# Taking -I into the triangle: two TensorE products replaced by one GpSimd subtraction in a gated delta-rule layer

## The chip, the cores and the metric

One core of a Trainium2 chip runs the whole kernel. The metric is the device time in microseconds, as a median of runs.

## The reference, cut to what matters

The layer is a gated delta-rule attention (2 sequences of 2048 tokens, width 256, 16 value heads of 128x128 state) followed by a sparse feed-forward part. The part that matters here is the recurrence:

```python
def step(state, inp):
    q_t, k_t, v_t, g_t, b_t = inp
    state = state * jnp.exp(g_t)[..., None, None]
    kv_mem = jnp.einsum('bhk,bhkv->bhv', k_t, state)
    delta = (v_t - kv_mem) * b_t[..., None]
    state = state + k_t[..., None] * delta[:, :, None, :]
    out = jnp.einsum('bhk,bhkv->bhv', q_t, state)
    return (state, out)
_, outs = lax.scan(step, state0, (qt, kt, vt, gt, bt))
```

The kernel computes it in chunks of 128 tokens. Inside a chunk the deltas solve a triangular system with the matrix I + L, where L is strictly triangular, so each head needs an inverse of a 128x128 unit triangle.

## The kernel before

The work is cut into 32 chunks of 128 tokens and 4 groups of 4 heads: 128 items, run as a software pipeline in which one pass of the loop holds projections of the item three ahead (a), the front of the item two ahead (f), the inversion of the next item (v) and the state update of the present one (w). GpSimd makes the triangle Ln = -L of item f and computes the inverses of its 16x16 diagonal blocks on 32 partitions; the triangle goes to DRAM, the blocks are read back, and the block inverses go out and come back as Xi and XiT. One pass later TensorE merges them in three levels (16 to 32 to 64 to 128): at each it forms Q = Ln^T times the inverse, VectorE masks Q, and two more products give the next inverse. At the first level a product of identities first puts I in bQ, and the level's mask has ones on the diagonal too. At the end one Newton step corrects the inverse: four exact float32 products with Ln and one product with -I make the residual in bQ, to which VectorE adds I. TensorE and the other engines run their own streams in fixed program order and meet at semaphores.

Of the kernel before, what the change touches and what calls it, by code (L numbers as in the profile page):

```python
# [32 lines left out]
F32 = mybir.dt.float32  # L33
F32R = mybir.dt.float32r
BF16 = mybir.dt.bfloat16
ALU = mybir.AluOpType
# [3 lines left out]
P = 128  # L40
# [4 lines left out]
GH = HV // GROUPS  # L45
# [20 lines left out]
C_LEVEL = C_KQ + 2 * P  # L66
# [3 lines left out]
def constants(chunks, chunks_of_batch):  # L70

    r = np.arange(P)
    f = np.zeros((P, C_KEEP + 3 * chunks + 4), np.float32)
    f[:, C_IDENT:C_IDENT + P] = np.eye(P)
    f[:, C_TRI:C_TRI + P] = r[:, None] <= r[None, :]
    f[:, C_ONES:C_ONES + P] = 1.0
    f[:, C_KQ:C_KQ + P] = 1.0
    f[:, C_KQ + P:C_KQ + 2 * P] = -(r[:, None] < r[None, :]).astype(np.float32)
    for n in range(LEVELS):
        b = r >> (LO + n)  # L80
        f[:, C_LEVEL + n * P:C_LEVEL + (n + 1) * P] = (b[:, None] % 2 == 1) & (b[None, :] == b[:, None] - 1)
    f[:, C_LEVEL:C_LEVEL + P] += np.eye(P)
    last = np.arange(chunks) % chunks_of_batch == chunks_of_batch - 1
    f[:, C_KEEP:C_KEEP + chunks] = ~last
    f[:, C_KEEP + chunks:C_KEEP + 2 * chunks] = OFF * last
    f[:, C_KEEP + 2 * chunks:C_KEEP + 3 * chunks] = -1.0 * last
    c = C_KEEP + 3 * chunks
    f[:, c] = L2_EPS
    for n in range(3):
        f[n, c + 1 + n] = 1.0  # L90
    h = np.zeros((P, 14 * P), np.float32)
    h[:, 0:P] = np.eye(P)
    h[:, P:5 * P] = np.tile(OFF * (r[:, None] > r[None, :]), (1, GH))
    for n in range(GH):
        for part in range(3):
            h[2 * GH * part + n, (5 + n) * P:(6 + n) * P] = 1.0
            h[2 * GH * part + GH + n, (9 + n) * P:(10 + n) * P] = 1.0
    h[0:3, 13 * P:14 * P] = 1.0
    return f, h


def layer_kernel(nc, x, wqkv, conv, wz, wba, rows, cols, wout, shared1, wlat, shared2, wup, rw, rw2,
# [6 lines left out]
    with ctx:  # L109
        def sb(name, shape, dt=F32):  # L110
            return ctx.enter_context(nc.sbuf_tensor(name, shape, dt))

        def psum(name):
            return ctx.enter_context(nc.psum_tensor(name, [P, 512], F32))
# [15 lines left out]
        Cf = sb("Cf", [P, constf.shape[1]])  # L130
        Ch = sb("Ch", [P, 14 * P], BF16)
        IdR = sb("IdR", [P, GH, P], F32R)
        NegR = sb("NegR", [P, P], F32R)
        Zf = sb("Zf", [P, HV * P])
        BabS = sb("BabS", [P, 2, 2 * HV])
        ident = Cf[:, C_IDENT:C_IDENT + P]
        tri = Cf[:, C_TRI:C_TRI + P]
        ones = Cf[:, C_ONES:C_ONES + P]
        identb = Ch[:, 0:P]
# [45 lines left out]
        Ln = sb("Ln", [P, 2, GH, P])  # L185
        LnR = sb("LnR", [P, GH, P], F32R)
# [3 lines left out]
        XiT = sb("XiT", [P, GH, P], F32R)  # L190
# [53 lines left out]
        bQ, bX, bXT, bF0, bF1, bB, bS, bD = [psum(n) for n in ("bQ", "bX", "bXT", "bF0", "bF1", "bB", "bS", "bD")]  # L244

        def heads(bank):
            return bank[:, :].rearrange("p (h n) -> p h n", n=P)


        BASE_STEPS = 2 + sum(2 * (3 if n == 1 else BASE // (2 << n) + n) for n in range(1, LO))  # L250
# [3 lines left out]
            q_full=LEVELS + 1, xt_full=LEVELS, x_full=LEVELS - 1, xr_full=1, c_full=1,  # L254
# [6 lines left out]
            bk_done=1, tails_done=2, convqk_done=TAPS, convv_done=TAPS, sse_done=1, epq_done=1, kkq_done=1, hg_done=4, parts_done=5,  # L261
            q_done=LEVELS + 1, tt_done=1, r_done=2, o_done=2, s_done=2, so_done=1, vv_done=1, core_done=1, acc_done=1,

            h_done=5, neg_done=1, at_done=1, kd_done=2, base_done=BASE_STEPS,

            ln_out=16, lc_in=16, xs_out=32, xs_seen=1, xb_in=32,
        )
# [11 lines left out]
        sem = {k: ctx.enter_context(nc.semaphore(k)) for k in count}  # L279
# [14 lines left out]
        def at(name, w, k=None):  # L294

            each = (per_item if name in per_item else per_chunk)[name]
            t, g = w if name in per_item else (w, 0)
            k = each if k is None else k
            assert 1 <= k <= each, name
            return (t + 1) * count[name] + g * each + k  # L300

        def ahead(w, n):

            t, g = w
            return t + (g + n) // GROUPS, (g + n) % GROUPS
# [62 lines left out]
        LOADS = [(whole(d), src) for d, src in (  # L368
            (Norm, cols), (Wout, wout), (Sh1, shared1), (Wlat, wlat), (Sh2, shared2), (Rw, rw), (Rw2, rw2))]
        LOADS += [(Wup[0:LAT, :], wup)]  # L370
        SETUP = 15
        block = ctx.enter_context(nc.Block())


# [77 lines left out]
        def _(pe):  # L452
            mm = nc.tensor.matmul
# [80 lines left out]
            def invert_q(v, n, front=None):  # L534
                if n == 0:
                    if front:
                        pe.wait_ge(sem["ex_done"], at("ex_done", ahead(v, 1)))
                    else:
                        pe.wait_ge(sem["q_done"], at("q_done", ahead(v, -1)))
                    pe.wait_ge(sem["xb_in"], at("xb_in", v))  # L540
                    mm(bQ[:, :], identb, identb.unsqueeze(1).to_broadcast([P, GH, P]), start=True, stop=True)
                    pe.wait_ge(sem["lnr_done"], at("lnr_done", v))
                else:
                    pe.wait_ge(sem["xt_done"], at("xt_done", v, n))
                    pe.wait_ge(sem["q_done"], at("q_done", v, n))
                for h in range(GH):
                    last = mm(heads(bQ)[:, h, :], LnR[:, h, :], XiT[:, h, :], start=(n > 0), stop=True,  # L547
                                  skip_group_check=True)
                last.then_inc(sem["q_full"], 1)

            def invert_xt(v, n, front=None):
# [27 lines left out]

            def residual(v):  # L580
                g = v[1]
                pe.wait_ge(sem["neg_done"], at("neg_done", v))
                for h in range(GH):
                    mm(heads(bQ)[:, h, :], Ln[:, g % 2, h, :], XiT[:, h, :].bitcast(F32), start=(h == 0), stop=False,
                       skip_group_check=True)
                mm(bQ[:, :], NegR[:, :], XiT[:, :, :], start=False, stop=True, skip_group_check=True)\
                    .then_inc(sem["q_full"], 1)

            def correct(v):
                pe.wait_ge(sem["xi_done"], at("xi_done", v))  # L590
# [153 lines left out]
            def item(w, stages):  # L744
# [36 lines left out]
                if invert:  # L781
                    invert_q(v, 0, front)
# [13 lines left out]
                if invert:  # L796
                    invert_q(v, 1)
# [40 lines left out]

            pe.wait_ge(setup, SETUP)
            pe.wait_ge(early, 16 * len(EARLY))  # L840
# [4 lines left out]
        def _(act):  # L845
# [9 lines left out]
            op(Rows[:, 0:HV], Rows[:, 0:HV], ACT.Exp).then_inc(alog_exp, 1)  # L855
            act.wait_ge(setup, SETUP)
            act.wait_ge(early, 16 * len(EARLY))
# [70 lines left out]
                op(Ex[:, :, :], heads(bQ), ACT.Exp).then_inc(sem["ex_done"], 1)  # L928

            def rounded_l(f):  # L930
                act.wait_ge(sem["neg_done"], at("neg_done", f))
                act.wait_ge(sem["q_full"], at("q_full", ahead(f, -1), LEVELS))
                op(LnR[:, :, :], Ln[:, f[1] % 2, :, :], ACT.Copy).then_inc(sem["lnr_done"], 1)

# [171 lines left out]
        def _(dve):  # L1106
            tt, ts, stt = nc.vector.tensor_tensor, nc.vector.tensor_scalar, nc.vector.scalar_tensor_tensor
            done = [0]

            def link(ins):  # L1110
                done[0] += 1
                ins.then_inc(setup, 1)
                dve.wait_ge(setup, done[0])
# [15 lines left out]
            stage = Gz[:, :, :, :].rearrange("p a b c -> p (a b c)")[:, 0:14 * P]  # L1129
            link(nc.vector.tensor_copy(Ch[:, :], stage))  # L1130
            link(nc.vector.tensor_copy(IdR[:, :, :], ident.unsqueeze(1).to_broadcast([P, GH, P])))
            link(ts(NegR[:, :], ident, -1.0, None, ALU.mult))

            link(tt(BabS[:, 0, :], BabS[:, 0, :], BabS[:, 1, :], ALU.add))
            dve.wait_ge(alog_exp, 1)
            link(ts(Rows[:, 0:HV], Rows[:, 0:HV], -1.0, None, ALU.mult))
            assert done[0] == SETUP, done[0]

# [338 lines left out]
        def _(pool):  # L1477
            tt = nc.gpsimd.tensor_tensor
            pool.wait_ge(setup, SETUP)

# [6 lines left out]
            def attention(f):  # L1487
                decayed(AT[:, f[1], :, :], 0).then_inc(sem["at_done"], 1)
# [43 lines left out]
            def minus_l(f):  # L1532
# [4 lines left out]
                pool.wait_ge(sem["lnr_done"], at("lnr_done", ahead(f, -2)))  # L1537
                decayed(Ln[:, f[1] % 2, :, :], 1).then_inc(sem["neg_done"], 1)

            def decay_keys(w):  # L1540
                t, g = w
                for p in range(2):
                    pool.wait_ge(sem["ds_full"], at("ds_full", ahead(w, -1), p + 1))
                    pool.wait_ge(sem["kn_done"], at("kn_done", w))
                    pool.wait_ge(sem["sc_done"], at("sc_done", w))
                    tt(Kd[:, p, :, :], Kn[:, g, p:p + 1, :].to_broadcast([P, 2, P]),
                       Sc[:, g, GH + 2 * p:GH + 2 * p + 2].unsqueeze(2).to_broadcast([P, 2, P]), ALU.mult)\
                        .then_inc(sem["kd_done"], 1)
# [62 lines left out]
            def item(w, stages):  # L1611
                t, g = w
                a, f, v, u = ahead(w, 3), ahead(w, 2), ahead(w, 1), ahead(w, -1)
                new, front, invert, state, post, e, c = [s in stages for s in "afispec"]
                if front:
                    exponents(f)
                if new:
                    before_first(a)
                if state:
                    decay_keys(w)  # L1620
                if front:
                    minus_l(f)
                    attention(f)
                    base_inverse(f)

            run(pool, item)
# [54 lines left out]
```

## Time and profile before

| what | before |
|---|---|
| time, median of 3 runs | 3361.04 us (3360.9 to 3364.18) |
| span of the profiled execution | 3361.6 us |
| TensorE matmul busy | 3184.6 us (95%), 23968 instructions |
| TensorE weight load busy | 2828.4 us (84%) |
| VectorE busy | 2731.3 us (81%) |
| ScalarE busy | 2411.1 us (72%) |
| GpSimd busy | 2147.3 us (64%), 5380 instructions |
| chain that ended last | TensorE 66%, ScalarE 14%, VectorE 5%, GpSimd 5%, issue 5%, DMA 4% |

The span is that of one profiled execution; it lies within the three timed runs. The chain is followed back from the last instruction, at each step to whatever released it. A matmul's own duration contains its passage through the pipeline, so consecutive matmuls overlap, while a piece of the chain holds only the time that it adds.

### The profile page before, as it was taken

How to read it: one execution, taken by the hardware profiler on the slowest of the kernel's cores; microseconds unless marked ns; L12 is line 12 of the kernel's file. 1: busy time of each engine (PE TensorE's matmuls, PEld its weight loads, DVE VectorE, ACT ScalarE, POOL GpSimd, SP SyncE). 2: the span in 40 equal slices, each digit the busy share in tenths (PEclk: the TensorE clock that was granted, in tenths of full speed). 3: DMA queues.
4: the chain of work that ended last, by engine and by line, in shares of the span. 5: the costliest groups of instructions: out<-in, count | busy, mean ns of one | idle time of the engine just before them, and what ended most of it. 6: DMA issues, size and time to landing. Idle time of an engine off the chain costs nothing.

```text
span 3361.6 us, 77100 instructions
## 1 busy us (share of the span) xinstructions
PE 3184.6 (95%) x23968; PEld 2828.4 (84%) x23968; DVE 2731.3 (81%) x8720; ACT 2411.1 (72%) x5922; POOL 2147.3 (64%) x5380
## 2 busy tenths in 40 slices
PE   4999999999999999999999999999999999999996
PEld 3888888888888888888888888888888888888885
DVE  4788888888888888888888888888888888888874
ACT  3777777777777777777777777777777777777762
POOL 3766666666666666666666666666666666666660
PEclk8999999999999999999999999999999999999997
DMA  4111111111111111111111111111111111111110
GB/s 182 43 40 38 44 40 35 45 41 38 39 45 35 39 47 38 36 45 38 38 45 41 36 37 46 38 39 47 37 35 45 41 38 42 43 35 39 47 36 11
DMA packets 424113, 144.75 MB, mean 43 GB/s; under 512 B 211168, under 2 KB 421664, under 8 KB 423200
## 3 DMA queue, kind: packets, MB, share of 16 engines
q1 hardware_dynamic: 423712, 139.83, 15.9%
q8 instruction: 200, 3.28, 0.4%
q14 instruction: 201, 1.65, 0.2%
HBM read 93.11 MB, written 46.66 MB: 42 GB/s over the span
## 4 chain that ended last, share of the span: by engine, by line
PE 66%; ACT 14%; DVE 5%; issue 5%; POOL 5%; DMA 4%; SPq 0%; ACTq 0%; DVEq 0%; POOLq 0%
PE bF L474 8%; PE bB L648 6%; PE bQ L547 5%; ACT L850 4%; PE bXT L560 4%; PE bB L733 3%; PE bB L720 3%; PE bS L615 3%; PE bD L630 3%; PE bS L623 3%; PE bF L485 3%; PE bS L607 3%; PE bF L487 3%; PE bD L608 2%; PE bX L570 2%
## 5 line engine op out<-in xcount | busy, mean ns | idle before, releaser
L1151 DVE SCALAR_TENSOR_TENSOR Y<-bF,Cv,Y 128x127 f32<-128x127 f32 (+2 forms) x3072 | 852.2, 339 | 8.3 <-ACT Y L867 3.4
L474 PE MATMUL bF<-XnT,Wqkv 128*128 128x128 f32 x4096 | 530.9, 277 | 0.5 <-ACT XnT L986 0.5
L474 PEld LDWEIGHTS bF<-XnT,Wqkv 128*128 128x128 f32 x4096 | 504.4, 193 | 9.3 <-issue 1.8
L867 ACT ACTIVATE Y<-bF,Cv 128x128 f32<-128x128 f32 x1024 | 383.4, 455 | 102.5 <-PE bF L474 102.5
L937 ACT ACTIVATE XiT<-bXT 128x512 fp32r<-128x512 f32 x384 | 229.0, 596 | 298.0 <-PE bXT L560 293.4
L1590 POOL TENSOR_TENSOR Tp<-Tp 32x64 f32<-32x64 f32 (+2 forms) x768 | 362.1, 472 | 60.2
L1194 DVE TENSOR_TENSOR Qi<-bQ,Cf 128x512 fp32r<-128x512 f32 x384 | 262.8, 684 | 98.1 <-PE bQ L547 97.0
L850 ACT ACT_TABLE_LOAD x257 | 329.7, 1283 | 5.4 <-PEq L1674 0.7
L560 PEld LDWEIGHTS bXT<-Qi,Xi 128*128 128x128 f32 x1536 | 221.8, 191 | 118.0 <-issue 88.8
L560 PE MATMUL bXT<-Qi,Xi 128*128 128x128 f32 x1536 | 298.7, 317 | 14.3 <-DVE Qi L1194 2.5
L1583 POOL TENSOR_TENSOR Tp<-Yb,Tm 32x64 f32<-32x64 f32 (+1 forms) x384 | 276.0, 719 | 30.1
L1583 POOL TENSOR_TENSOR Tp<-Cb,Yb 32x64 f32<-32x64 f32 (+1 forms) x384 | 274.6, 715 | 30.1
L1598 POOL TENSOR_TENSOR Yb<-Cb,Cf 32x8 fp32r<-32x8 f32 x128 | 25.9, 202 | 402.1 <-DMA Cb<-DL 402.1
L547 PE MATMUL bQ<-XiT,LnR 128*128 128x128 f32 x1536 | 264.2, 295 | 19.6 <-ACT XiT L937 19.5
L547 PEld LDWEIGHTS bQ<-XiT,LnR 128*128 128x128 f32 x1536 | 211.6, 191 | 41.1 <-ACT XiT L937 29.1
L648 PE MATMUL bB<-Wout,CoT 128*128 128x256 f32 x1024 | 244.2, 382 | 0.9 <-ACT CoT L973 0.8
L1484 POOL TENSOR_TENSOR Ln<-Ex,KKQ 128x512 f32<-128x512 f32 x128 | 163.1, 1274 | 125.6 <-issue 121.7
L944 ACT ACTIVATE Xi<-bX 128x512 fp32r<-128x512 f32 x384 | 228.4, 595 | 3.6 <-PE bX L577 2.3
L1517 POOL TENSOR_TENSOR HG<-LnbG,Lnk 128x4 f32<-128x4 f32 x128 | 29.2, 228 | 295.5 <-ACT Lnk L900 295.4
L648 PEld LDWEIGHTS bB<-Wout,CoT 128*128 128x128 f32 x1024 | 185.9, 192 | 21.6 <-ACT CoT L973 1.2
L615 PE MATMUL bS<-R,Tt 128*128 128x128 f32 x1024 | 165.9, 285 | 9.9 <-DVE Tt L1210 9.9
L1020 ACT ACTIVATE Rl<-bB 128x512 f32<-128x512 f32 x124 | 74.1, 597 | 139.0 <-PE bF L721 139.0
(234 smaller groups left out, 9269.8 us busy)
## 6 DMA issues: line engine op xcount, KB each, us to landing
DL<-Ln SPq DMA_DIRECT2D x128, 256.0 KB, 2.2
XiT<-DX SPq DMA_DIRECT2D x128, 256.0 KB, 2.8
Xi<-DX SPq DMA_DIRECT2D x128, 256.0 KB, 3.2
DX<-Yb SPq DMA_DIRECT2D x256, 32.0 KB, 1.9
Xf<-x SPq DMA_DIRECT2D x32, 128.0 KB, 3.1
Wqkv<-wqkv SPq DMA_DIRECT2D x4, 1024.0 KB, 17.0
Cb<-DL SPq DMA_DIRECT2D x128, 32.0 KB, 1.9
Xr<-x SPq DMA_DIRECT2D x32, 128.0 KB, 3.3
```

Of the source, the lines that this page charges most:

```text
L474: last = mm(bank[:, i, :], Wqkv[:, k, c:c + P], XnT[:, k, :], start=(k == 0), stop=(k == KT - 1))
L547: last = mm(heads(bQ)[:, h, :], LnR[:, h, :], XiT[:, h, :], start=(n > 0), stop=True, skip_group_check=True)
L560: last = mm(heads(bXT)[:, h, :], Xi[:, h, :], Qi[:, h, :], start=(n == 0 and h == 0), stop=True, skip_group_check=True)
L615: last = mm(heads(bS)[:, i, :], Tt[:, 2 * p + i, :], R[:, i, :], start=True, stop=True)
L648: last = mm(bB[:, 0:HID], CoT[:, h, :], Wout[:, g * GH + h, :], start=(h == 0), stop=(h == GH - 1))
L850: nc.scalar.add_instruction(mybir.InstLoadActFuncSet(name=nc.get_next_instruction_name(), act_func_set_id=TABLES[name], engine=mybir.Engin ...
L867: last = op(Y[:, tile, :], bank[:, i, :], ACT.Identity, scale=c[:, TAPS - 1:TAPS], bias=c[:, TAPS:TAPS + 1])
L937: op(XiT[:, :, :], heads(bXT), ACT.Copy).then_inc(sem["xt_done"], 1)
L1151: last = stt(y, bank[:, i, 0:P - shift], Cv[:, g * TILES + tile, n:n + 1], y, ALU.mult, ALU.add)
L1194: tt(Qi[:, :, :], heads(bQ), level, ALU.mult).then_inc(sem["q_done"], 1)
L1583: then(tt(view(Tp[:, :], p * m ** 3, [[m * m, m], [m, m], [1, m]]), pair(left, p), pair(right, p), ALU.mult))
L1590: then(tt(lo, lo, hi, ALU.add))
```

## The change

GpSimd gets one more operation per item, `minus_one`, which subtracts the identity from each head's triangle in place, once the plain triangle has been stored to DRAM. ScalarE's rounded copy LnR and TensorE's residual wait for it. With Ln - I in place of Ln, the two products that supplied the identity parts (L541 and L586) are gone; the first level's mask has -1 on its diagonal.

```diff
-    f[:, C_LEVEL:C_LEVEL + P] += np.eye(P)
+    f[:, C_LEVEL:C_LEVEL + P] -= np.eye(P)
...
                     pe.wait_ge(sem["xb_in"], at("xb_in", v))
-                    mm(bQ[:, :], identb, identb.unsqueeze(1).to_broadcast([P, GH, P]), start=True, stop=True)
                     pe.wait_ge(sem["lnr_done"], at("lnr_done", v))
...
                 for h in range(GH):
-                    last = mm(heads(bQ)[:, h, :], LnR[:, h, :], XiT[:, h, :], start=(n > 0), stop=True,
-                                  skip_group_check=True)
+                    last = mm(heads(bQ)[:, h, :], LnR[:, h, :], XiT[:, h, :], start=True, stop=True)
...
             def residual(v):
                 g = v[1]
-                pe.wait_ge(sem["neg_done"], at("neg_done", v))
+                pe.wait_ge(sem["lni_done"], at("lni_done", v))
                 for h in range(GH):
-                    mm(heads(bQ)[:, h, :], Ln[:, g % 2, h, :], XiT[:, h, :].bitcast(F32), start=(h == 0), stop=False,
-                       skip_group_check=True)
-                mm(bQ[:, :], NegR[:, :], XiT[:, :, :], start=False, stop=True, skip_group_check=True)\
-                    .then_inc(sem["q_full"], 1)
+                    last = mm(heads(bQ)[:, h, :], Ln[:, g % 2, h, :], XiT[:, h, :].bitcast(F32), start=True, stop=True)
+                last.then_inc(sem["q_full"], 1)
...
             def rounded_l(f):
-                act.wait_ge(sem["neg_done"], at("neg_done", f))
+                act.wait_ge(sem["lni_done"], at("lni_done", f))
...
+            def minus_one(f):
+                pool.wait_ge(sem["neg_done"], at("neg_done", f))
+                pool.wait_ge(sem["ln_out"], at("ln_out", f))
+                tt(Ln[:, f[1] % 2, :, :], Ln[:, f[1] % 2, :, :], ident.unsqueeze(1).to_broadcast([P, GH, P]), ALU.subtract)\
+                    .then_inc(sem["lni_done"], 1)
...
                 if front:
                     minus_l(f)
                     attention(f)
+                    minus_one(f)
                     base_inverse(f)
```

## Rows read from the trace of the kernel before

**Rows 1.** Groups, TensorE: operation, count | busy us, mean ns | idle us before <-releasers

```profile
L541 PE MATMUL bQ<-Ch 128*128 128x512 bf16 x128 | 48.5, 379 | 9.3 <-DMA Xi<-DX 9.2
```

**Rows 2.** Chain of waits, 1690 to 1760 us: start us, us, what

```profile
1691.03 0.22 PE bQ L541
...
1716.87 2.17 DMA DL<-Ln
...
1719.05 2.58 DMA Cb<-DL
...
1741.34 0.38 PE bQ L541
...
1756.37 0.23 PE bQ L586
```

**Rows 3.** Costliest groups of the page, two GpSimd lines.

```profile
L1598 POOL TENSOR_TENSOR Yb<-Cb,Cf 32x8 fp32r<-32x8 f32 x128 | 25.9, 202 | 402.1 <-DMA Cb<-DL 402.1
...
L1484 POOL TENSOR_TENSOR Ln<-Ex,KKQ 128x512 f32<-128x512 f32 x128 | 163.1, 1274 | 125.6 <-issue 121.7
```

More of the change, by code:

```diff
@@ L132, in layer_kernel @@
         IdR = sb("IdR", [P, GH, P], F32R)
-        NegR = sb("NegR", [P, P], F32R)
         Zf = sb("Zf", [P, HV * P])
@@ L262, in layer_kernel @@
             q_done=LEVELS + 1, tt_done=1, r_done=2, o_done=2, s_done=2, so_done=1, vv_done=1, core_done=1, acc_done=1,
-            h_done=5, neg_done=1, at_done=1, kd_done=2, base_done=BASE_STEPS,
+            h_done=5, neg_done=1, lni_done=1, at_done=1, kd_done=2, base_done=BASE_STEPS,
             ln_out=16, lc_in=16, xs_out=32, xs_seen=1, xb_in=32,
@@ L370, in layer_kernel @@
         LOADS += [(Wup[0:LAT, :], wup)]
-        SETUP = 15
+        SETUP = 14
         block = ctx.enter_context(nc.Block())
@@ L1131, in _ @@
             link(nc.vector.tensor_copy(IdR[:, :, :], ident.unsqueeze(1).to_broadcast([P, GH, P])))
-            link(ts(NegR[:, :], ident, -1.0, None, ALU.mult))
             link(tt(BabS[:, 0, :], BabS[:, 0, :], BabS[:, 1, :], ALU.add))
```

## The prediction

> The kernel is bound by TensorE almost all the way (95% of the span busy), so the two removed products per item count where the chain of waits runs through TensorE. The chain charges the identity product 0.22 us and the -1 product 0.23 us [rows 2]. There are 128 items [rows 1], so the most that can come off is 128 x 0.45 = 57.6 us, which would be 3303 us.
>
> Not all of it lies on the path. In the stretch from 1690 to 1760 us the chain leaves TensorE once in four items: it goes through ScalarE, GpSimd's triangle, the store and load of the triangle (landing 1719.04 and 1721.63) and the base inverse, and comes back to TensorE only at 1741.34, at the identity product [rows 2]. There the identity product still goes away, but the -1 products of that item and of the one before it do not count. TensorE waited for the blocks' load 11 times of 128, 9.2 us in all [rows 1], so that side chain is tight but mostly not last. I count all 128 identity products (28 us) and between two and three of four -1 products (15 to 22 us): 43 to 50 us. I take a little off because a shorter TensorE stream meets ScalarE and the side chain more often: about 44 us.
>
> What is added is a GpSimd subtraction of 128x512, priced by its neighbour at 1.27 us [rows 3]. GpSimd can start it when the triangle's store has landed (1719.04) and must be free when the blocks' load lands (1721.63), 2.6 us later [rows 2]; it is idle there, 402.1 us over 128 items [rows 3]. So it fits and delays nothing.
>
> The strongest way to the other side: the subtraction does hold up the base inverse by its full 1.27 us, and the side chain, already tight, then ends last in every fourth item; 32 x 1.27 = 41 us lost against 44 gained, and if it binds in half of the items, 81 us lost, about 3398 us.
>
> I predict 3317 us, range 3300 to 3342; faster by over 0.2% 0.91, within 0.2% 0.05, slower 0.04.

## The result, and the profile after

| what | before | after |
|---|---|---|
| time, median of 7 runs | 3360.9 us (3359.87 to 3364.18) | 3352.03 us (3346.56 to 3358.29) |
| ratio after/before | | 0.9973, 95% interval 0.9963 to 0.9983 |
| span of the profiled execution | 3361.6 us | 3354.6 us |
| TensorE matmul busy | 3184.6 us (95%) | 3132.4 us (93%) |
| VectorE busy | 2731.3 us (81%) | 2745.2 us (82%) |
| GpSimd busy | 2147.3 us (64%) | 2302.6 us (69%) |

The change made the kernel faster by 9 us, not by 44. The profiled execution after is one of the slower of the seven (3356.77 us), so the two spans differ by 7.0 us only. By the table TensorE's busy time fell by 3184.6 - 3132.4 = 52.2 us, and its idle time rose by 45.2 us. A part of this is not real: the trace after lacks the 128 records of one product that both kernels run (L527 before), and the idle time ahead of the product behind it rose from 0.0 to 7.4 us in their place. TensorE's groups (line engine op, out<-in, count | busy us, mean ns | idle us before <- releaser), two lines before and one after:

```profile
L529 PE MATMUL bQ<-PartsT,Ch 128*128 128x128 bf16 x512 | 49.7, 220 | 0.0
...
L527 PE MATMUL bQ<-Ch 128*128 128x512 bf16 x128 | 48.8, 381 | 0.0
```

```profile
L528 PE MATMUL bQ<-PartsT,Ch 128*128 128x128 bf16 x512 | 50.0, 220 | 7.4 <-issue 0.8
```

So TensorE's idle time rose by about 45.2 - 7.4 = 37.8 us, and its busy time fell by some 45 us. That is most of the 57.6 us that the prediction had as the most, and nearly all of it came back as idle time. The page's chain of waits shows the same. Before, its shares were TensorE 66%, VectorE 5%; after, VectorE has 15%:

```profile
PE 61%; ACT 16%; DVE 15%; issue 6%; POOL 1%; DMA 1%; SPq 0%; ACTq 0%; DVEq 0%; POOLq 0%
```

Where TensorE's idle time went is read from its list of waits (what waited <- what it waited for: us in total, times, longest us). Before:

```profile
PE bX L593 <- ACT Xi L944: 8.6, 32, 1.3
...
PE bXT L560 <- DVE Qi L1194: 2.5, 4, 0.9
```

After, where L560 has become L557 and L593 has become L588:

```profile
PE bXT L557 <- DVE Qi L1188: 34.0, 94, 1.4
...
PE bX L588 <- ACT Xi L939: 22.9, 65, 1.3
```

The list of waits shows the first wait 31.5 us longer and the second 14.3 us. How much idle time was added is read from all idle time ahead of the same groups. Before:

```profile
L560 PE MATMUL bXT<-Qi,Xi 128*128 128x128 f32 x1536 | 298.7, 317 | 14.3 <-DVE Qi L1194 2.5
...
L593 PE MATMUL bX<-Xi,Qi 128*128 128x128 f32 x512 | 83.8, 286 | 9.3 <-ACT Xi L944 8.6 <-DVE Qi L1196 0.2
```

After, with a third group that had no idle time before:

```profile
L557 PE MATMUL bXT<-Qi,Xi 128*128 128x128 f32 x1536 | 299.5, 318 | 34.0 <-DVE Qi L1188 34.0
...
L588 PE MATMUL bX<-Xi,Qi 128*128 128x128 f32 x512 | 83.5, 285 | 22.9 <-ACT Xi L939 22.9
...
L662 PE MATMUL bB<-Gl,Cf 128*128 128x16 f32 x64 | 11.5, 255 | 4.2 <-ACT HnT L997 4.0
```

The first grew by 19.7 us: 11.8 of its 14.3 us before were idle time too, only put down to no engine. The second grew by 13.6 us and the third by 4.2 us, together 37.5 of the 37.8 us. The first and the third stand behind the removed identity product (VectorE's masked Qi of the first merging level, and a ScalarE copy that a small product needs), the second behind the removed -1 product (ScalarE's copy of Xi, needed by the correction).

TensorE's granted clock does not explain the missing gain. It was 1.00, the upper of its two levels (2.4 GHz), in every stretch of 4 us from 300 to 3200 us, before and after. The means of the two profiled executions, 0.989 and 0.987, differ by 0.002, which is 7 us of the span at the most (an estimate).

The timeline shows how the first wait arises (start us, us, engine line op, tiles, [idle before <- releaser]). Before, from the product L630, whose result VectorE's update of the state S reads, to the first level's product L560:

```profile
1714.90 0.61 PE L630 MATMUL bD<-Z,Kd 128*128 128x128 f32 x4
...
1715.55 0.60 DVE L1234 SCALAR_TENSOR_TENSOR S<-S,Sc,bD 128x128 f32<-128x128 f32 x2
...
1716.07 1.10 DVE L1151 SCALAR_TENSOR_TENSOR Y<-bF,Cv,Y 128x125 f32<-128x125 f32 x4
...
1716.24 0.38 PE L541 MATMUL bQ<-Ch 128*128 128x512 bf16 x1
...
1717.09 0.22 DVE L1165 SCALAR_TENSOR_TENSOR Tails<-bF,Cf,Bk 128x12 f32<-128x12 f32 x1
...
1717.23 0.68 DVE L1194 TENSOR_TENSOR Qi<-bQ,Cf 128x512 fp32r<-128x512 f32 x1
1717.33 0.59 PE L608 MATMUL bD<-S,QK 128*128 128x256 f32 x2
...
1718.05 0.63 PE L560 MATMUL bXT<-Qi,Xi 128*128 128x128 f32 x4
```

The same stretch after:

```profile
1711.96 0.61 PE L625 MATMUL bD<-Z,Kd 128*128 128x128 f32 x4
...
1712.61 0.61 DVE L1228 SCALAR_TENSOR_TENSOR S<-S,Sc,bD 128x128 f32<-128x128 f32 x2
...
1713.14 1.10 DVE L1145 SCALAR_TENSOR_TENSOR Y<-bF,Cv,Y 128x125 f32<-128x125 f32 x4
...
1714.16 0.22 DVE L1159 SCALAR_TENSOR_TENSOR Tails<-bF,Cf,Bk 128x12 f32<-128x12 f32 x1
1714.19 0.59 PE L603 MATMUL bD<-S,QK 128*128 128x256 f32 x2
1714.30 0.68 DVE L1188 TENSOR_TENSOR Qi<-bQ,Cf 128x512 fp32r<-128x512 f32 x1
...
1715.12 0.63 PE L557 MATMUL bXT<-Qi,Xi 128*128 128x128 f32 x4 [0.34 <-DVE Qi L1188]
```

Before, TensorE's last product ahead of the level (L608) ended at 1717.92 and VectorE's Qi at 1717.91: a tie. After, TensorE ends at 1714.78, VectorE at 1714.98. In both cases the level's product starts 0.14 us after the end of Qi (1718.05 and 1715.12), so already before TensorE had nothing in hand against VectorE. VectorE goes from one operation to the next without idle time here. From the first product to the level's product it is 3.15 us before and 3.16 us after. The identity product is gone from the stretch and the stretch is as long as it was.

GpSimd's added subtraction is where it was expected. Its own group, and that of the first step behind it, which had 402.1 us of idle time [rows 3] (line engine op, out<-in, count | busy us, mean ns | idle us before <- releaser):

```profile
L1537 POOL TENSOR_TENSOR Ln<-Ln,Cf 128x512 f32<-128x512 f32 x128 | 163.1, 1274 | 145.1 <-DMA DL<-Ln 145.1
...
L1598 POOL TENSOR_TENSOR Yb<-Cb,Cf 32x8 fp32r<-32x8 f32 x128 | 25.7, 201 | 91.3 <-DMA Cb<-DL 91.3
```

But one small VectorE operation became longer, from 354 to 459 ns in the mean. The group before and after:

```profile
L1175 DVE TENSOR_TENSOR Y<-Y,Hd 128x12 f32<-128x12 f32 x256 | 90.6, 354 | 0.3 <-issue 0.3
```

```profile
L1169 DVE TENSOR_TENSOR Y<-Y,Hd 128x12 f32<-128x12 f32 x256 | 117.5, 459 | 0.3 <-issue 0.3
```

The timeline after shows one such case: an operation whose median is 0.17 us takes 1.26 us while the subtraction runs, and both end within 0.03 us of each other.

```profile
1740.56 1.27 POOL L1537 TENSOR_TENSOR Ln<-Ln,Cf 128x512 f32<-128x512 f32 x1 [1.08 <-DMA DL<-Ln]
1740.60 1.26 DVE L1169 TENSOR_TENSOR Y<-Y,Hd 128x12 f32<-128x12 f32 x1
```

That makes two theories. A: the freed TensorE time fell into waits for VectorE and ScalarE whose chains were as long as TensorE's before. B: the products were worth their 43 to 50 us, and the subtraction, by holding VectorE's addition, took most of it back.

### The profile page after: what moved, and what is told of

Same layout as the page of the kernel before. It is cut to its first block, busy times and chain, and to the rows that moved or that the text cites. A ratio compares the mean times of both kernels' runs of the same rounds, so it can differ in the third digit from the quotient of the medians.

```text
span 3354.6 us, 76716 instructions
## 1 busy us (share of the span) xinstructions
PE 3132.4 (93%) x23584; PEld 2790.1 (83%) x23712; DVE 2745.2 (82%) x8719; ACT 2408.8 (72%) x5922; POOL 2302.6 (69%) x5508
## 4 chain that ended last, share of the span: by engine, by line
PE 61%; ACT 16%; DVE 15%; issue 6%; POOL 1%; DMA 1%; SPq 0%; ACTq 0%; DVEq 0%; POOLq 0%
PE bB L643 7%; PE bF L473 6%; DVE Y L1145 6%; ACT L845 5%; PE bXT L557 4%; PE bQ L545 4%; PE bB L728 3%; PE bB L715 3%; PE bS L610 3%; PE bS L618 3%; PE bF L484 3%; PE bD L625 3%; PE bF L486 3%; PE bX L567 2%; PE bQ L581 2%
## 5 line engine op out<-in xcount | busy, mean ns | idle before, releaser
L557 PEld LDWEIGHTS bXT<-Qi,Xi 128*128 128x128 f32 x1536 | 222.4, 192 | 137.7 <-issue 107.5
L557 PE MATMUL bXT<-Qi,Xi 128*128 128x128 f32 x1536 | 299.5, 318 | 34.0 <-DVE Qi L1188 34.0
L545 PE MATMUL bQ<-XiT,LnR 128*128 128x128 f32 x1536 | 252.0, 287 | 29.1 <-ACT XiT L932 19.7
L1537 POOL TENSOR_TENSOR Ln<-Ln,Cf 128x512 f32<-128x512 f32 x128 | 163.1, 1274 | 145.1 <-DMA DL<-Ln 145.1
L545 PEld LDWEIGHTS bQ<-XiT,LnR 128*128 128x128 f32 x1536 | 203.0, 192 | 48.3 <-ACT XiT L932 29.2
```

What stands on the lines that cost most here:

```text
L557: last = mm(heads(bXT)[:, h, :], Xi[:, h, :], Qi[:, h, :], start=(n == 0 and h == 0), stop=True, skip_group_check=True)
```

## The experiments

All were timed beside the kernel before on the same chip, and ratios are to it. On the same scale the change has 0.9973 (0.9963 to 0.9983).

**The subtraction alone.** The kernel before with both products, and GpSimd's operation (here of zeros) with its waits.

```diff
+            def minus_one(f):
+                pool.wait_ge(sem["neg_done"], at("neg_done", f))
+                pool.wait_ge(sem["ln_out"], at("ln_out", f))
+                tt(Ln[:, f[1] % 2, :, :], Ln[:, f[1] % 2, :, :], Nil[:, :].unsqueeze(1).to_broadcast([P, GH, P]), ALU.subtract)\
+                    .then_inc(sem["lni_done"], 1)
```

> The kernel before, with both products kept, plus GpSimd's extra 128x512 subtraction (of zeros) in the same place and with the same waits. Theory A (the freed TensorE time is taken by waits for VectorE and ScalarE that were there all along; the subtraction costs nearly nothing): 3358 to 3366 us against about 3361, with VectorE's addition of Hd to Y longer (354 ns mean becomes about 460) but in idle time. Theory B (the removal would give the full 43 to 50 us, and the subtraction takes most of it back, by holding VectorE's addition of Hd to Y and what follows it): 3390 to 3400 us.

Measured: 3367.03 us against 3365.16, ratio 1.0009 (0.9998 to 1.0019): about 3 us, at most 6, and no difference is within the interval. VectorE's addition did get longer, and it cost next to nothing:

```profile
L1177 DVE TENSOR_TENSOR Y<-Y,Hd 128x12 f32<-128x12 f32 x256 | 112.9, 441 | 0.3 <-issue 0.3
```

**The products alone gone.** The changed kernel without the subtraction, whose identity parts are left out of the computation; what waited for the subtraction waits for the plain triangle again.

```diff
-                    minus_one(f)
```

> The changed kernel without the subtraction on GpSimd, its waiters going back to the plain triangle; the identity parts are left out of the computation. Theory A: the gain stays small without the subtraction too, 3343 to 3352 us, and TensorE still waits some 30 us for the first level's masked Qi. Theory B: 3311 to 3320 us.

Measured: 3353.82 us against 3365.16, ratio 0.9964 (0.9951 to 0.9976), or 12 us; in microseconds it is 2 us above the range that theory A gave, since the kernel before took 3365 here. The addition is back at 363 ns, and the wait is still there, so B falls. This trace has all records of TensorE: against the kernel before it is busy 3184.6 - 3137.4 = 47.2 us less and idle 38.6 us longer, in a span of 3353.0 us.

```profile
PE bXT L557 <- DVE Qi L1188: 33.3, 95, 0.9
```

**The identity product back**, as a product of zeros, in the changed kernel.

```diff
+                    mm(bQ[:, :], Nilb[:, :], identb.unsqueeze(1).to_broadcast([P, GH, P]), start=True, stop=True)
```

> The changed kernel with a 128x512 bfloat16 product of zeros back where the identity product was. Theory A: the product fills the time in which TensorE would wait for Qi, so it costs only 0 to 8 us, 3350 to 3360 us, and the wait for Qi falls from 34.0 us to below 5. Theory B (each product counts its 0.22 us): 28 us, 3378 to 3382 us.

Measured: 3354.22 us against 3365.16, ratio 0.9970 (0.9959 to 0.9982). With 128 products more the kernel takes what the changed one takes, as far as these intervals of 0.1% (4 us) to each side can tell. This trace too has all records, so it is set beside the other complete one, of the run without the subtraction: TensorE is busy 3160.8 - 3137.4 = 23.4 us longer and idle 191.6 us instead of 215.6, 24.0 us less. The listed wait for Qi is back at its value before:

```profile
PE bXT L560 <- DVE Qi L1192: 2.7, 4, 0.9
```

**The -1 product back**, as a product of zeros, in the changed kernel.

```diff
+                mm(bQ[:, :], NilR[:, :], XiT[:, :, :], start=False, stop=True, skip_group_check=True)\
+                    .then_inc(sem["q_full"], 1)
```

> The changed kernel with a 128x512 product of zeros back in the residual, where the product with -1 was. Theory A: that product was on TensorE's path only in about half of the items; in the rest ScalarE's copy of Xi ends last, so it costs 10 to 18 us, 3361 to 3369 us against about 3352, and the wait of the correction for Xi falls from 22.9 us to about 9. Theory B (each product counts its 0.23 us): 29 us or more, 3380 us.

Measured: 3362.48 us against 3363.32, ratio 0.9999 (0.9990 to 1.0008). So taking this product out is worth 0.9999 - 0.9973 = 0.26%, about 9 us of the 128 x 0.23 = 29.4 us that the chain charges for it; the theory's 10 to 18 us was a little high. The complete traces agree: from the kernel before to the one with only the -1 product gone (the run above) TensorE's busy time fell by 3184.6 - 3160.8 = 23.8 us, its idle time rose by 14.6 us, and the span fell by 9.2 us. The wait behind it went back to where it was before:

```profile
PE bX L591 <- ACT Xi L942: 8.6, 32, 1.3
```

**The mask ahead of the last tap.** The changed kernel with two pieces of VectorE's order exchanged.

```diff
+                if invert:
+                    mask_q(v, 0)
                 if new:
                     taps(a, 0, 0)
                     tails_out(a, 0)
                 if c and g == 1:
                     chunk_front(t + 1, "gc")
-                if invert:
-                    mask_q(v, 0)
```

> The changed kernel, with VectorE's mask of the first level put ahead of the last tap of the first half and the tails. Theory A: VectorE's chain (state update, tap, tails, mask) ends after TensorE's since the identity product is gone; with 1.3 us less in front of the mask the wait for Qi at the first level's products (34.0 us, 94 times) falls below 5 us and the time drops to 3315 to 3335 us, unless the late tap makes a new wait. Theory B: the mask's place does not matter, 3346 to 3358 us.

Measured: 3503.83 us against 3365.16, ratio 1.0416 (1.0398 to 1.0433): a miss. The wait for Qi did shrink, to 4.3 us (in TensorE's groups), but the late tap made a larger one, for the addition of Hd to Y ahead of the experts' products. That addition now ends together with GpSimd's subtraction in 87 of 256 cases, where it was 24 in the changed kernel, and its mean is 642 ns. TensorE's waits and VectorE's group:

```profile
PE bB L715 <- DVE Y L1169: 72.3, 60, 1.8
```

```profile
L1169 DVE TENSOR_TENSOR Y<-Y,Hd 128x12 f32<-128x12 f32 x256 | 164.2, 642 | 0.3 <-issue 0.3
```

TensorE also has 3200.4 us of busy time for a set of products that took 3137.4 us in the run without the subtraction. The waits explain about half of the loss. Most of the other half goes with the clock, whose mean was 0.975 against 0.987 in the changed kernel. In one place TensorE had waited 1.77 us for the addition, until 1543.23 us; from 1544 to 1548 us its granted clock was 0.50, the lower of the two levels (1.2 GHz), and a product of the experts took 0.42 us where the same one takes 0.27 us at 1730 us. By the means, 0.012 x 3494 = 42 us of full speed were lost (an estimate), of 63 us; the remaining 20 us are open. This run shows that the wait for Qi moves with VectorE's order, and not what its removal is worth.

**Only the tails behind the mask.** The gentler form: the tap stays in its place.

```diff
                 if new:
                     taps(a, 0, 0)
-                    tails_out(a, 0)
                 if c and g == 1:
                     chunk_front(t + 1, "gc")
                 if invert:
                     mask_q(v, 0)
+                if new:
+                    tails_out(a, 0)
```

> The changed kernel with only VectorE's Tails operation (0.14 us in the chain) moved from ahead of the first level's mask to behind it; the last tap stays where it is. Theory A: the chain of VectorE ahead of the mask is what the freed TensorE time waits for, so 0.14 us less there takes 0.1 to 0.15 us off the wait of 0.36 us (34.0 us over 94 times becomes 18 to 25 us) and the time falls by 8 to 18 us, to 3334 to 3346 us where the changed kernel takes 3352. Theory B: the order of two VectorE operations changes nothing, within 3 us of the changed kernel.

Measured: 3348.38 us against 3363.32, ratio 0.9955 (0.9941 to 0.9968), which is 0.18%, 6 us, better than the change; the intervals of the two just overlap, so the gain in time is not shown beyond noise. The wait fell by 12.6 us:

```profile
PE bXT L557 <- DVE Qi L1188: 21.4, 94, 1.1
```

The wait is as theory A has it (18 to 25 us), and the direction too; the gain in time is below its 8 us.

## Why the prediction was wrong

The main cause: the freed TensorE time turned into waits for two other engines whose work ended at about the same moment as TensorE's: some 45 us of TensorE's busy time went, and its idle time rose by about 38 us. The identity product was worth nothing that could be measured. With it put back (as a product of zeros) in the changed kernel the ratio to the kernel before was 0.9970 (0.9959 to 0.9982), against 0.9973 (0.9963 to 0.9983) without it. The 9 us come from the -1 product: with that one put back the ratio was 0.9999 (0.9990 to 1.0008). The measured 3352 us lie outside the stated range of 3300 to 3342 us.

Point by point:

- *TensorE bounds the kernel, 95% busy, and the chain charges the two products 0.22 and 0.23 us.* The durations are nearly right: with both products out, and no subtraction, a trace with all its records has TensorE busy for 47.2 us less, of the 57.6 us. The conclusion is not. Followed over the whole kernel, the chain holds the identity product 116 times (27.2 us) and the -1 product 62 times (14.7 us), together 42 us. So the prediction's 43 to 50 us was a fair reading of the chain, and 9 us came of it. A chain that is followed back from the end names one of several paths of equal length, and shows no slack of the others. The Trainium skill, on the page "Perfetto Trace Analysis", section "Identifying the Most-Contended Engine", says that the matmul busy share is not a good measure of how near TensorE is to its limit. That is said of its peak, and no run here measures that. What this case shows beside it is that a busy share of 95% did not make each product count: 128 identity products less made no measurable difference.
- *All 128 identity products count, 28 us.* This is the step that failed; they were worth nothing that could be measured. Between the product that the new state needs and the first level's product VectorE has the state update, four taps, the tails and the mask to do, and this took as long as TensorE's products with the identity product among them (ends at 1717.91 and 1717.92 us). Without it TensorE is idle ahead of the level's products for 34.0 us instead of 14.3, always for the mask, and 4.2 us longer ahead of a small product that needs a ScalarE copy. These 23.9 us are what the products had taken: with the identity product back, TensorE was busy 23.4 us longer and idle 24.0 us less. The stretch took 3.15 us before and 3.16 us after. When VectorE's 0.14 us of tails were moved behind the mask, that wait fell to 21.4 us; the time was 6 us less, with intervals that just overlap. The prediction's own rows also had a gap here: they show the identity product in the chain at 1691.03 and 1741.34 us, two items apart, and the one between, at 1716.24 us, is not in it.
- *Two to three of four -1 products count, 15 to 22 us.* Too large: they were worth about 9 us. That some of them would not count, because the chain runs through ScalarE there, was right. The correction waits for ScalarE's copy of Xi, which follows two table loads and four activations; this wait rose from 8.6 us in 32 places to 22.9 us in 65 of 128, 0.22 us for each of the 65, which is one product. So half of the products gave nothing, the low end of the forecast. And the others were priced too high: with this product alone out, TensorE was busy 23.8 us less where 128 x 0.23 is 29.4, and of the 23.8 us 14.6 came back as idle time.
- *A shorter TensorE stream meets ScalarE and the side chain more often, a little off.* That was the right thought with far too small a price: TensorE's idle time rose by about 38 us. And the side chain that the prediction watched, GpSimd's inverse with its stores and loads, was not what came up: after the change GpSimd and DMA have 1% each of the chain of waits.
- *The subtraction fits into GpSimd's idle time and delays nothing.* Nearly so. GpSimd's idle time ahead of the base inverse fell from 402.1 to 91.3 us and is still all for the load of the blocks, so the inverse starts when the load lands, as before. Alone, in the kernel before, the subtraction gave a ratio of 1.0009 (0.9998 to 1.0019), about 3 us. Leaving it out of the changed kernel gave 0.9964 where the change has 0.9973, and their intervals overlap.
- *The other side.* The forecast way to a slower kernel, the base inverse held up by the subtraction, did not occur: GpSimd's share of the chain fell from 5% to 1%.

Could it have been seen beforehand? Yes, in the timeline of the kernel before: for a product that is to be removed, look at the next place where TensorE needs another engine's result, and at when that result was ready. Here it was ready at the moment when TensorE came (1717.91 and 1717.92 us).

## What to carry to other kernels

Before you count a removed instruction at its duration, go from it to the next wait on its engine and measure by how much the awaited result was early; the saving up to there is at most that slack. In a kernel that has been balanced until its engines tie, the slack is near zero in many places, and removing one engine's work shows in the time only as far as its rival in the same stretch gets shorter too (less of VectorE's work ahead of the mask did shorten TensorE's wait, by 12.6 us; that it shortened the kernel is within noise). When you reorder the rival to make room, move the smallest piece that lies ahead of the tie: a tap of 1.1 us and the tails, both moved behind the mask, made the kernel 4.2% slower than the one before the change, while moving only the tails of 0.14 us made nothing slower (0.45% faster than the kernel before, 0.18% faster than the change).

## What the runs showed of the hardware

A small VectorE addition of two SBUF tiles (128x12, median 0.17 us) takes up to 1.5 us when it meets a GpSimd operation, and then ends with it: 1.26 us beside GpSimd's 1.27 us subtraction. In the kernel before, 46 of its 256 occurrences took over 0.3 us; in the changed kernel 73 did, 24 of them beside the subtraction. Each of them ended within 0.06 us of the end of a GpSimd operation. The profile shows this time as busy time of VectorE, not as a wait. Its mean was 354 ns in the kernel before, 441 ns with the subtraction added alone, 363 ns in the changed kernel without the subtraction and 459 ns with it. By contrast the mask Qi, which reads one operand from PSUM, kept 684 to 686 ns in all runs. The Trainium skill, on the page "SBUF — State Buffer", section "SBUF: two separate sides", describes an exclusive lock between VectorE and GpSimd, held for a whole instruction, for VectorE operations with two SBUF inputs among others; the traces agree, with these numbers. So a GpSimd operation that fits into GpSimd's idle time can still lengthen another engine's, and whether this costs anything depends on the order: about 3 us, at most 6, in the order of the kernel before, and part of a 72.3 us wait once the addition had been moved to where TensorE needed it.

TensorE's granted clock fell behind some of these waits. With the mask ahead of the tap and the tails, TensorE once waited 1.77 us for that addition, and from 1544 to 1548 us, just behind it, the granted clock was 0.50 (1.2 GHz) and its products took 0.42 us instead of 0.27. In that run 44 stretches of 4 us between 300 and 3370 us had a granted clock below 0.99, and none from 300 to 3200 us in the kernel before or in the changed one. So a wait can cost more than its own length: by the mean granted clock (0.975 against 0.987 in the changed kernel) 0.012 x 3494 = 42 us of full speed were lost in that run, an estimate, beside some 78 us more of idle time (3493.9 - 3200.4 = 293.5 us against 215.6 in the changed kernel without the subtraction).
